# Attention rebuilt on 64-row tiles per head, with one shared tile for the row maxima

### What does this kernel compute?

```python
# x (4, 1024, 256), ctx (4, 154, 256), mask (4, 154): True = key left out, 16 heads of 16
q = layernorm(x) @ W_Q + b_Q;  k = ctx @ W_K + b_K;  v = ctx @ W_V + b_V
sim = einsum('bhqd,bhkd->bhqk', q, k) / sqrt(16)
attn = softmax(where(mask, finfo.min, sim))
x = x + tanh(g_xattn[0]) * ((attn @ v) @ W_O + b_O)
# feed-forward, weights are integers times 1/127, hidden 768
h = silu(layernorm(x) @ w_gate.T) * (layernorm(x) @ w_up.T)
out = x + tanh(g_ffn[0]) * (h @ w_down.T)
```

### What was edited?

The two heads of a pair now stand on rows 0 to 63 and 64 to 127, each with its own 50 rows of stack. Scores take 128 keys of one head per step; the remaining 26 keys of four heads each share one bank in 32-row parts, so a half chunk of 8 heads has 10 steps. Row maxima are computed by four matmuls of 154 columns (two heads by two pairs) into one tile of two banks, which one reduction reads. The input rows are split into float16 parts before their transposes, not after; mask and unit rows come by DMA from small rows, and the large fills are gone. All chunks are written out without a loop. The feed-forward is untouched.

```diff
--- before.py
+++ after.py
+HEAD_ROWS = 64
+MASK_ROW = 3 * DH
+MAX_ROW = MASK_ROW + 1
+STACK_ROWS = MAX_ROW + 1
...
+UNIT_PAIRS = 2
+UNITS = TILES * HALF_PAIRS // UNIT_PAIRS
...
+    mx = st.enter_context(nc.psum_tensor("mx", [P, 2, 512], F32))
+    st_bank = [bank(f"st_bank{i}") for i in range(2)]
+    pv_bank = [bank(f"pv_bank{i}") for i in range(GROUPS)]
...
-    mx_bank = [bank(f"mx_bank{i}") for i in range(3)]
-    st_bank = [bank(f"st_bank{i}") for i in range(2)]
-    pv_bank = bank("pv_bank")
...
+            def split_x(n):
+                pool.wait_ge(normed, n + 1)
                 pool.wait_ge(xt_psum, DT * n)
-                rows_n = x_sb[:, bass.ds(TILES * (0 if isinstance(n, int) and n == CHUNKS else n), TILES), :]
-                pool.tensor_tensor(xh[:], rows_n,
-                                   mean_var[:, :, 0:1].broadcast_to([P, TILES, DIM]), ALU.subtract).then_inc(centred, 1)
-                pool.wait_ge(centred, n)
-                pool.tensor_tensor(xh[:], xh[:], rstd[:].unsqueeze(2).broadcast_to([P, TILES, DIM]),
-                                   ALU.mult).then_inc(normed, 1)
+                pool.tensor_copy(x16[:, 0], xh[:]).then_inc(x_high, 1)
+                pool.wait_ge(x_high, n + 1)
+                pool.tensor_tensor(x16[:, 1], xh[:], x16[:, 0], ALU.subtract).then_inc(x_split, 1)
...
+            for c in range(CHUNKS):
+                for s in range(DT * STEPS):
+                    exp_step(c, *divmod(s, STEPS))
+                    if s == 2 and c:
+                        pv_copy(half - 1, 0)
+                    if s == 3 and c:
+                        pv_copy(half - 1, 1)
+                    if s in (3, 4) and c + 2 < CHUNKS:
+                        xt_copy(c + 2, s - 3)
+                    if s == 7 and c + 2 < CHUNKS:
+                        q_copy(c + 2, 0)
+                    if s == 8 and c:
+                        at_copy(half - 1)
+                    if s == 9 and c + 2 < CHUNKS:
+                        q_copy(c + 2, 1)
...
-            def max_tile(n, m):
-                t, p = max_place(m)
-                if m == 0 and not first(n):
-                    dve.wait_ge(mxt_psum, n)
-                dve.wait_ge(mx_psum, MX * n + m + 1)
-                dve.tensor_reduce(neg_max[:, t, 2 * p:2 * p + 2],
-                                  mx_bank[m % 3][:, 0:PAIR_KEYS].rearrange("q (r k) -> q r k", r=2),
-                                  AX.X, ALU.max, negate=True).then_inc(mx_reduced, 1)
...
+            def max_unit(n, t, v):
+                tile, w = divmod(v, HALF_PAIRS // UNIT_PAIRS)
+                if v == 0 and n:
+                    dve.wait_ge(mxt_psum, DT * (n - 1) + t + 1)
+                dve.wait_ge(mx_psum, UNITS * (DT * n + t) + v + 1)
+                dve.tensor_reduce(neg_max[:, tile, t, :, UNIT_PAIRS * w:UNIT_PAIRS * (w + 1)],
+                                  mx[:, :, 0:UNIT_PAIRS * KEYS].rearrange("q r (a k) -> q r a k", a=UNIT_PAIRS),
+                                  AX.X, ALU.max, negate=True).then_inc(mx_reduced, 1)
...
-            def max_scores(n, b, parity, m):
-                t, p = max_place(m)
-                if m % (MX // DT) == 0:
-                    pe.wait_ge(q_stacked[m // (MX // DT)], 16 * STACK_DMAS * (n + 1))
-                    if m == 0 and not first(n):
-                        pe.wait_ge(mxt_sb, n)
-                before = m - 3 if m >= 3 else (MX - 2, MX - 1, MX - 3)[m] - MX
-                pe.wait_ge(mx_reduced, MX * n + (before + 1 + CREDIT["mx_reduced"]))
-                pe.matmul(mx_bank[m % 3][:, 0:PAIR_KEYS], q_stack[0:MAX_ROW, parity, p, P * t:P * t + P],
-                          k_stack[0:MAX_ROW, p // HALF_PAIRS, b, p % HALF_PAIRS, :], start=True, stop=True).then_inc(mx_psum, 1)
...
+            def max_unit(n, t, v, first_r):
+                b, parity = n // PER_BATCH, n % 2
+                tile, w = divmod(v, HALF_PAIRS // UNIT_PAIRS)
+                if v == 0:
+                    pe.wait_ge(q_stacked[t], 16 * Q_STACK_DMAS * (n + 1))
+                    pe.wait_ge(mxt_sb, DT * n + t)
+                pe.wait_ge(mx_reduced, UNITS * (DT * n + t) + v)
+                for r in (first_r, 1 - first_r):
+                    rows = slice(HEAD_ROWS * r, HEAD_ROWS * r + MAX_ROW)
+                    for a in range(UNIT_PAIRS):
+                        p = HALF_PAIRS * t + UNIT_PAIRS * w + a
+                        last = pe.matmul(mx[:, r, KEYS * a:KEYS * a + KEYS],
+                                         q_stack[rows, parity, p, P * tile:P * tile + P],
+                                         k_stack[rows, p, b, 0:KEYS], start=True, stop=True)
+                last.then_inc(mx_psum, 1)
...
-            def scores(c, b, parity, i):
-                if i == 0:
-                    pe.wait_ge(max_stacked, 16 * 2 * (c + 1))
-                tile, p = i % 3, i // 3
-                m = TILE_ROWS[tile]
-                pe.wait_ge(exp_done, ST_PER_CHUNK * c + (i - 1 + CREDIT["exp_done"]))
-                pe.matmul(st_bank[i % 2][0:m, :], k_stack[:, p // HALF_PAIRS, b, p % HALF_PAIRS, ROWS * tile:ROWS * tile + m],
-                          q_stack[:, parity, p, :], start=True, stop=True).then_inc(st_psum, 1)
...
+            def scores(c, t, k):
+                half, b, parity = DT * c + t, c // PER_BATCH, c % 2
+                if k == 0:
+                    pe.wait_ge(max_stacked[t], 32 * (c + 1))
+                if STEPS * half + k >= 2:
+                    pe.wait_ge(exp_done, STEPS * half + k - 1)
+                r = k % 2
+                rows = slice(HEAD_ROWS * r, HEAD_ROWS * r + STACK_ROWS)
+                if k < HALF_HEADS:
+                    p = HALF_PAIRS * t + k // 2
+                    last = pe.matmul(st_bank[r][:, :], k_stack[rows, p, b, 0:FULL], q_stack[rows, parity, p, :],
+                                     start=True, stop=True)
+                else:
+                    for q in range(HALF_PAIRS):
+                        p = HALF_PAIRS * t + q
+                        last = pe.matmul(st_bank[r][QUAD * q:QUAD * q + QUAD, :], k_stack[rows, p, b, FULL:KEYS_PAD],
+                                         q_stack[rows, parity, p, :], start=True, stop=True)
+                last.then_inc(st_psum, 1)
...
-            def values(c, b, g, second):
-                if not second:
-                    pe.wait_ge(exp_done, ST_PER_CHUNK * c + (ST_PER_GROUP * (g + 1) + CREDIT["exp_done"]))
-                    pe.wait_ge(v_ready[g], 16 * b + 16)
-                    pe.wait_ge(pv_sb, GROUPS * c + (g + CREDIT["pv_sb"]))
-                for p in range(2):
-                    for part in (2 * second, 2 * second + 1):
-                        tile, r = PV_PARTS[part]
-                        at = 32 * (2 * p + r)
-                        last = pe.matmul(
-                            pv_bank[at:at + 32, :],
-                            v_cur[:, 2 * g + p, part, :, :].rearrange("k e d -> k (e d)"),
-                            probs[:, (ST_PER_GROUP * g + 3 * p + tile) % (2 * ST_PER_GROUP), :],
-                            start=not second, stop=bool(second))
-                if second:
-                    last.then_inc(pv_psum, 1)
...
+            def values(half, g):
+                c, t = divmod(half, DT)
+                pe.wait_ge(exp_done, STEPS * half + 4 * g + 4)
+                if half:
+                    pe.wait_ge(pv_sb, GROUPS * (half - 1) + g + 1)
+                for x in range(4):
+                    pe.matmul(pv_bank[g][QUAD * x:QUAD * x + QUAD, :], v_full[:, c // PER_BATCH, HALF_HEADS * t + 4 * g + x, :],
+                              probs[:, half % 2, 4 * g + x, :], start=True, stop=False)
+            def rest_values(half):
+                c, t = divmod(half, DT)
+                pe.wait_ge(exp_done, STEPS * half + STEPS)
+                for r in range(2):
+                    for q in range(HALF_PAIRS):
+                        rows = slice(QUAD * q, QUAD * q + REST)
+                        at = QUAD * (2 * (q % 2) + r)
+                        last = pe.matmul(pv_bank[q // 2][at:at + QUAD, :], v_rest[rows, c // PER_BATCH, t, r, :],
+                                         probs[rows, half % 2, HALF_HEADS + r, :], start=False, stop=True)
+                last.then_inc(pv_psum, 1)
...
+            for c in range(CHUNKS):
+                half = DT * c
+                for s in range(DT * STEPS):
+                    t, k = divmod(s, STEPS)
+                    if k < UNITS and c + 1 < CHUNKS:
+                        max_unit(c + 1, t, k, k % 2)
+                    scores(c, t, k)
+                    if s == 0 and c:
+                        values(half - 1, 1)
+                    if s == 1 and c:
+                        rest_values(half - 1)
+                    if s == 2 and c + 2 < CHUNKS:
+                        if c:
+                            pe.wait_ge(att_done, GROUPS * (half - 2) + 2)
+                        else:
```

(180 more changed lines are left out.)

866 lines of the change are left out of this document (347 added, 519 removed).

### What does the profiler show before the change?

How to read it: one execution, slowest core, us unless ns; L and a number is a source line. 1 busy time by engine, 2 the same in 40 slices (tenths; PEclk the granted TensorE clock), 3 DMA queues, 4 the chain that set the end, 5 groups by cost and what they waited for, 6 DMA issues and landing times. The chain is left out here.

```text
span 453.5 us, 8142 instructions
## 1 busy us (share of the span) xinstructions
PE 400.8 (88%) x2374; PEld 213.4 (47%) x2374; DVE 298.8 (66%) x706; ACT 231.8 (51%) x421; POOL 96.2 (21%) x96
## 2 busy tenths in 40 slices
PE   1798508999989999989999989998999999999993
PEld 1455302354543553443544534435566566566553
DVE  5678502877856858747768567615969779778661
ACT  2183205666554566546655655765734444443440
POOL 8429380332060060150230400001011011001000
PEclk9998956999998999999999999999999999999999
DMA  7386039412031030030120210000001101101111
GB/s 202 75 193 154 23 96 328 149 58 68 22 100 31 0 117 13 22 119 0 36 85 20 78 53 3 0 1 0 3 1 46 46 0 46 46 0 46 48 46 49
DMA packets 31239, 27.48 MB, mean 61 GB/s; under 512 B 5936, under 2 KB 30688, under 8 KB 31216
## 3 DMA queue, kind: packets, MB, share of 16 engines
q1 hardware_dynamic: 31072, 27.08, 20.0%
q0 software_dynamic: 144, 0.12, 0.2%
HBM read 16.32 MB, written 9.02 MB: 56 GB/s over the span
## 5 line engine op out<-in xcount | busy, mean ns | idle before, releaser
L606 ACT ACTIVATE probs<-st_bank 103x512 f32<-103x512 f32 (+1 forms) x192 | 105.4, 595 | 64.9 <-PE st_bank L925 64.1
L785 DVE TENSOR_REDUCE neg_max<-mx_bank 128x2 f32<-128x308 f32 x256 | 105.0, 470 | 48.5 <-PE mx_bank L910 48.2
L925 PE MATMUL st_bank<-q_stack,k_stack 128*103 128x512 f16 (+1 forms) x192 | 71.6, 401 | 17.1 <-DMA q_stack<-neg_max_t 14.9
L910 PE MATMUL mx_bank<-k_stack,q_stack 126*128 (+1 forms) x256 | 69.5, 306 | 8.6 <-DMA q_stack<-q_scratch 6.5
L939 PE MATMUL pv_bank<-probs,v_cur 128*32 128x512 f32 x512 | 69.7, 617 | 0.3 <-ACT probs L606 0.3
L132 POOL TENSOR_TENSOR var_eps<-mean_var,eps 128x4 f32<-128x4 f32 x16 | 3.2, 201 | 285.6 <-DVE mean_var L151 285.6
L1435 ACT ACTIVATE n_silu<-n_gate_bank 128x512 f32<-128x512 f32 x48 | 28.6, 597 | 58.5 <-PE n_gate_bank L1526 58.4
L910 PEld LDWEIGHTS mx_bank<-k_stack,q_stack 126*128 126x128 f16 x256 | 21.7, 99 | 66.1 <-DVE neg_max L785 40.9
L1486 DVE SCALAR_TENSOR_TENSOR n_hidden<-n_up_bank,n_silu 128x512 f32<-128x512 f32 x48 | 32.8, 684 | 26.4 <-PE n_up_bank L1526 26.2
L925 PEld LDWEIGHTS st_bank<-q_stack,k_stack 128*103 (+3 forms) x192 | 24.0, 129 | 43.0 <-DMA q_stack<-neg_max_t 15.3
L1540 PE MATMUL n_down_bank<-w_d,n_h_hi 128*128 128x256 f16 x192 | 42.9, 273 | 0.9 <-DVE n_h_lo L1466 0.9
(11 more groups left out here) (123 smaller groups left out, 543.4 us busy)
## 6 DMA issues: line engine op xcount, KB each, us to landing
q_stack<-q_scratch SPq DMA_DIRECT2D x48, 128.0 KB, 2.6
out_dram<-x_sb SPq DMA_DIRECT2D x7, 512.0 KB, 2.9
x_sb<-in_x_dram SPq DMA_DIRECT2D x1, 2560.0 KB, 10.2
q_scratch<-q_hi SPq DMA_DIRECT2D x16, 128.0 KB, 3.8
q_scratch<-q_lo SPq DMA_DIRECT2D x16, 128.0 KB, 2.5
v_cur<-v_all SPq DMA_DIRECT2D x16, 103.0 KB
x_sb<-in_x_dram SPq DMA_DIRECT2D x3, 512.0 KB, 5.7
ctx<-in_ctx_t_dram SPq DMA_DIRECT2D x4, 308.0 KB, 5.1
```

What stands on the lines that cost most here:

```text
L606: act.activation(probs[0:n, i % (2 * ST_PER_GROUP), :], st_bank[i % 2][0:n, :], ACT.Exp, scale=EXP_SCALE).then_inc(exp_done, 1)
L785: dve.tensor_reduce(neg_max[:, t, 2 * p:2 * p + 2], mx_bank[m % 3][:, 0:PAIR_KEYS].rearrange("q (r k) -> q r k", r=2), AX.X, ALU.max, nega ...
L910: pe.matmul(mx_bank[m % 3][:, 0:PAIR_KEYS], q_stack[0:MAX_ROW, parity, p, P * t:P * t + P], k_stack[0:MAX_ROW, p // HALF_PAIRS, b, p % HAL ...
L925: pe.matmul(st_bank[i % 2][0:m, :], k_stack[:, p // HALF_PAIRS, b, p % HALF_PAIRS, ROWS * tile:ROWS * tile + m], q_stack[:, parity, p, :], ...
```

### How long did it take before?

| | us |
|---|---|
| time, median of 3 runs (lowest, highest) | 455.69 (453.68, 456.33) |
| span of the profiled execution | 453.5 |
| PE busy in it | 400.8 (88%) |
| PEld busy | 213.4 (47%) |
| DVE busy | 298.8 (66%) |
| ACT busy | 231.8 (51%) |
| POOL busy | 96.2 (21%) |
| 92 to 123 us: PE / DVE / ACT busy | 30.70 / 22.86 / 18.65 |
| 300 to 453.5 us (feed-forward): PE busy | 143.29 |

### Faster or slower?

Slower: a run takes 9.8% more time than it did.

| | before | after |
|---|---|---|
| time, median of 6 runs (lowest, highest), us | 454.91 (453.67, 456.33) | 499.69 (497.24, 500.65) |
| ratio to before, 95% interval | | 1.0977 (1.0944 to 1.1009) |
| span of the profiled execution, us | 453.5 | 495.6 |
| mean granted TensorE clock | 0.968 | 0.901 |
| DVE / ACT busy, us | 298.8 / 231.8 | 286.7 / 213.5 |

The account below looks back on a forecast made before the run. The prediction took the attention part before to be bound by TensorE's own work, and the one maxima tile to change the path. It summed 455.7 + 16 (seven chunks) - 2 (last chunk) - 8 (start) to 461 us, range 436 to 479.

Parts of the forecast that it names:

- The mechanism in the middle: Attention chunks: one two-bank maxima tile makes TensorE wait for each reduction; 32 us a chunk, +2.3 us, times seven: +16.
- floor of about 1.3 us: Each of 16 steps with maxima: matmuls 0.28, 0.17 until VectorE starts, reduction 0.80, plus handover; 20.8 us a chunk.
- the four steps without maxima: Rest of a chunk: about 6 us added, among them two maximum transposes and copies and a wait for the attention output's copy.
- The yardstick: Chunk period of the kernel before, taken as 29.7 us, from 155.35 to 185.06.
- I count only -8: Start: large fills and the queue before the first scores go, but chunk 1's successor waits for GpSimd's split; -8 us.
- 2.3 us more for the first chunk: First chunk's share of the predicted +2.3 us a chunk, counted for seven chunks.
- the forecast (+6): Whole kernel: 455.7 + 16 - 2 - 8, about 461 us; slower was given 0.54.
- The last chunk: End of attention: it has no maxima and gets about 2 us shorter.
- The other side of the prediction: Attention: 64-row halves and 32-row parts overlap, TensorE's work falls to about 27 us, waits fit beneath; 427 us, faster 0.38.

### Why was the prediction wrong?

The main cause of the measured +44.8 us: the changed kernel has one tile for the row maxima, and TensorE and VectorE take turns on it. With nothing changed but shorter reductions (8 of 154 keys read) the kernel took 469.5 us instead of 499.7, so 30.2 us hang on the time that TensorE stands before that tile. Only part of it is the waits themselves: a stage at full clock got 1.5 us shorter, and 5.1 of the 27.2 us between the two profiled executions fell after the last maxima, where only the clock differs. The other part is the first chunk: with chunk 2 prepared before the bias work the kernel took 484.1 us, 15.6 less; 8.9 us of it lie ahead of the end of chunk 1's maxima, the rest at the end of attention, where the clock was fuller. With both edits it took 450.7 us, 4.4 below the kernel before beside it.

That it is the waiting and not the amount of VectorE's work is shown by the kernel before itself: made to wait for the last reduction instead of the third last, with the same work, it went from 455.4 to 573.1 us. In the changed kernel no run holds VectorE's work fixed and takes the waits away, but VectorE was not short of time there: it stood idle 94.4 us ahead of its 128 reductions, nearly all of it waiting for TensorE.

Point by point:

- **The mechanism in the middle was right, one term of it too small.** The prediction said that one tile sets a floor of about 1.3 us on each of 16 steps, 20.8 us, plus 5 us where TensorE has more work, plus 6 us for the four steps without maxima, together 32 us for a chunk. Bare steps took 1.21 us, and in a full-clock stage of 33.7 us the 16 steps took 25.2. The four steps without maxima, with the two transposes and copies of the maxima, took 8.5 us, not 6: TensorE waits 1.6 us for the copies and 1.3 us for the copy of the attention output. No run took the waits for ScalarE alone.
- **The yardstick was too short.** The prediction took 29.7 us for a chunk of the kernel before, from one pair of rows; over six stages it is 31.2 us, since every second one lasts 31.6 to 34.0. Measured against that the change costs 3.4 us a stage, not 2.3: 20.2 us over six, where the prediction had 14.
- **The failed step is the start: "I count only -8", with 2.3 us more for the first chunk, came out at +14.** That is 20 of the 36 us between the forecast (+6) and the difference of the profiled spans (+42). Two things were left out. The 16 units of chunk 0's maxima take turns too, with hardly any other work to fill the waits: from 29.0 to 55.9 us, where the kernel before needed 31.1 to 48.9. Short reductions took 3.7 of those 9 us away and brought up a wait of 3.0 us for GpSimd; the rest was not isolated. And GpSimd's queue was named but not added up: bias for two chunks 4.64 us, the inverse of the standard deviation 1.3, normalisation 4.85 (it took 3.8 before, in two instructions), float16 part 1.04, remainder 2.12, all behind the bias at 62.7 us. The scores did start 6.3 us sooner, and TensorE then stood 9.73 us.
- **The clock was left out altogether.** The granted clock of the whole fell from 0.968 to 0.901; as time at the lower level (1.2 GHz), 2 x (1 - clock) x span, that is 98 us instead of 29. A stage with the clock full lasted 33.7 us and the one with a granted clock of 0.91, that is 6.8 us at the lower level, 36.4, so about 0.4 us is lost per us there while there is work (0.33 to 0.45 in the other stages). Behind the first chunk the change has some 38 us more of it, an estimate of 15 us. The last chunk, forecast 2 us shorter, was 5.5 longer: it took 39.5 us at a granted clock of 0.87, and 34.9 at 1.00 in the kernel with chunk 2 prepared first, so 4.6 of the 5.5 are the clock, and even at full clock it was not shorter. The untouched feed-forward got 2.3 us longer: in the eight kernels profiled here it took 141.6 to 142.2 us in the five that ran its first 3.4 us at half clock, and 139.9 to 140.4 in the three others. The Trainium skill, page "TensorE: Matmul & The Clock Gate", section "A second HAM failure mode: psum-queue depth-cycling", tells of a kernel whose frequent small pauses between groups of matmuls made the clock go up and down. The traces here agree in kind, but pauses alone do not tell: with the score matmul first TensorE waits 5.1 us a stage instead of 5.5, and the clock stays full.
- **The other side of the prediction had the work right.** It said that overlap of the 64-row halves brings TensorE's work to 27 us a chunk. 27.7 us were busy in a stage of 33.7: four maxima matmuls of 154 columns took 0.14 us together, where one of 308 columns had taken as much. But the waits did not fit beneath it. The Trainium skill, page "TensorEngine Tiling (Array Packing)", section "Gotcha 1: PSUM Pressure", says that matmuls on different row tiles may not write to one bank at the same time. By that rule the maxima of two row halves need two banks, and the eight banks of the kernel then leave room for one such tile. The trace does not bear the rule out for outputs on different partitions: the values of the remaining keys go from two 32-row parts into each of two banks, and the eight matmuls took 1.02 us, as long as four of full rows. The maxima of both halves would go to the same partitions of a bank; no run here tried that.

**The order within a step** (maxima first, scores last) was given no weight. With the score matmul first the kernel took 484.4 us, 15.3 less. At full clock a stage gains only 0.6 us, since the score goes out ahead of the wait for the copy of the maxima; most of the rest is time at the lower clock that this kernel does not have, in five stages of 33.04 us at a granted clock of 1.00. So a small change of order came with a gain several times its size through the clock. TensorE's busy share was 84% in those stages and 83% in the changed kernel's, where the clock fell (82% in its two stages at full clock), so busy share alone does not explain the difference. Why it falls in one and not in the other stays open, and with it how much of the 30 and the 15 us above came by the clock.

### What carries over to other kernels?

Count the buffers between two engines before counting their work: one tile that is filled and reduced in turn puts fill + handover + reduction on the path (1.21 us a step here), and everything queued behind the fill waits as well; releasing the tile in halves did not replace a second one (497.4 instead of 499.7 us). Take the length of a repeating stage from several periods, and add up the start by engine, above all a queue that waits for something late and has urgent work behind it. Where a change makes TensorE wait often, look at the granted clock in the profile too: a change that took only 0.6 us off a full-clock stage here went with 15 us less in all.

### What did the runs show of the hardware?

- Four f16 matmuls of 154 columns, two on rows 0 to 48 and two on rows 64 to 112, held TensorE for 0.14 us at full clock, as long as one of 308 columns in the kernel before.
- Sixteen f32 records of 26 rows and 512 columns, spread over row and column parts, took 1.02 us (164.30 to 165.32), as long as eight records of full rows (1.00 us, 176.96 to 177.96), though two row parts write to each bank.
- On VectorE one reduction of 616 elements took 0.80 us, two of 308 in sequence 0.86 (in the kernel whose tile is released bank by bank).
- TensorE's clock stayed full for 165 us at a busy share of 84% with the score matmul first, and fell in three of the same five stages at 83% in the changed kernel; no single wait in those was over 1.4 us.
